# Square root, transposed copy and router products one round later in the attention loop

### What is the reference?

```python
h = _L0_tok_ref(x, L0_tok_embed_weight, 512)          # 64 sequences x 256 tokens, 68 words, width 128
h = h + _L0_attn_ref(_layernorm(h, axis=-1), L0_attn_attention_weights)
h = h + _L0_ffn_ref(_layernorm(h, axis=-1), L0_ffn_router_w, ...)   # 8 experts, top 2
h = h + _L1_attn_ref(_layernorm(h, axis=-1), ...)     # state-space part
h = h + _L1_ffn_ref(_layernorm(h, axis=-1), ...)
...
def _L0_attn_ref(lstm_out, attention_weights):
    proj = jnp.einsum('bsd,de->bse', lstm_out, attention_weights)
    scores = jnp.tanh(jnp.einsum('bsd,btd->bst', proj, lstm_out))
    attn = jax.nn.softmax(scores, axis=-1)
    return jnp.einsum('bst,btd->bsd', attn, lstm_out)
...
    logits = xf @ router_w                # in _L0_ffn_ref
    gate_vals, idx = jax.lax.top_k(logits, K)
```

### Which lines change?

In ACT's loop the square root moves from round k-1 to round k-2 and the copy of the transposed rows from k-3 to k-4; in PE's loop the router products move from k-4 to k-5. Each of the two loops has one round more at its end. DVE, POOL and SP keep their order.

```diff
@@ PE
-            for k in range(B // GA + 4):
+            for k in range(B // GA + 5):
                 if k < B // GA:
                     pe.wait_ge(S["at_w"], k + 1)
                     wait_past(pe, "at_c", k - 1)
...
-                if k >= 4:
-                    if k == 4:
+                if k >= 5:
+                    if k == 5:
                         pe.wait_ge(S["w_trc"], 3)
-                    logits_of(k - 4)
+                    logits_of(k - 5)
@@ ACT
-            for k in range(B // GA + 3):
+            for k in range(B // GA + 4):
                 if k < B // GA:
                     wait_past(act, "at_num", k - 1)
                     for j in range(GA):
                         last = a.activation(weighted[:, k % 2, j, :], lne[:, :], ACT.Copy, scale=counts[:, k * GA + j:k * GA + j + 1])
                     last.then_inc(S["at_w"], 1)
-                if 0 <= k - 1 < B // GA:
-                    act.wait_ge(S["at_ss"], k)
-                    a.activation(sdv_h[:, (k - 1) % 4, :], ssq[:, (k - 1) % 4, :], ACT.Sqrt, bias=eps_ln[0:V, :], scale=1.0 / D).then_inc(S["at_sd"], 1)
-                if k >= 3:
-                    act.wait_ge(S["at_t"], k - 2)
-                    a.copy(hT[:, (k - 3) * GA * V:(k - 2) * GA * V], bank[(3, 7)[(k - 3) % 2]][:, 0:GA * V]).then_inc(S["at_s"], 1)
+                if 0 <= k - 2 < B // GA:
+                    act.wait_ge(S["at_ss"], k - 1)
+                    a.activation(sdv_h[:, (k - 2) % 4, :], ssq[:, (k - 2) % 4, :], ACT.Sqrt, bias=eps_ln[0:V, :], scale=1.0 / D).then_inc(S["at_sd"], 1)
+                if k >= 4:
+                    act.wait_ge(S["at_t"], k - 3)
+                    a.copy(hT[:, (k - 4) * GA * V:(k - 3) * GA * V], bank[(3, 7)[(k - 4) % 2]][:, 0:GA * V]).then_inc(S["at_s"], 1)
```

### Where does the old version spend its time?

One profiled execution on the slowest core, in us unless ns is written; L12 is line 12 of the kernel. 1 busy time (PEld: TensorE's weight loads), 2 busy tenths in 40 slices (PEclk: granted clock), 3 DMA queues, 4 the chain that ended last, 5 costly groups with the idle time before them and its releaser, 6 DMA issues. The chain is left out here.

```text
span 1185.0 us, 27412 instructions
## 1 busy us (share of the span) xinstructions
PE 963.9 (81%) x6319; PEld 838.2 (71%) x6319; DVE 967.1 (82%) x2670; ACT 656.9 (55%) x1886; POOL 841.7 (71%) x1179
## 2 busy tenths in 40 slices
PE   7355357999941135999999999999999999995998
PEld 4133357999940024889899999999999999994665
DVE  7655774777757753899999999999999999997897
ACT  6223104555522222677777777777777777773544
POOL 5344105777737741899999999999999999995443
PEclk9999999999985555999999999999999999997999
DMA  8011109999844430000000000000000000000233
GB/s 224 24 52 48 29 17 334 330 335 346 317 139 125 131 108 8 22 19 21 17 17 17 17 17 19 18 20 17 17 17 17 17 20 20 18 14 3 80 97 106
DMA packets 85746, 95.31 MB, mean 80 GB/s; under 512 B 9347, under 2 KB 70701, under 8 KB 85709
## 3 DMA queue, kind: packets, MB, share of 16 engines
q1 hardware_dynamic: 80908, 85.05, 22.2%
q0 software_dynamic: 4800, 9.84, 3.4%
HBM read 25.37 MB, written 24.90 MB: 42 GB/s over the span
## 5 line engine op out<-in xcount | busy, mean ns | idle before, releaser
L1463 DVE SCALAR_TENSOR_TENSOR late<-bank,tap_col,late 128x255 f32<-128x255 f32 (+2 forms) x384 | 154.9, 473 | 0.0
L519 POOL DMA_INDIRECT early<-xd,slot_row x82 | 79.0, 963 | 68.6 <-DVE slot_row L1317 49.8
L1453 DVE SCALAR_TENSOR_TENSOR late<-bank,tap_col,late 128x255 f32<-128x255 f32 (+2 forms) x192 | 92.1, 480 | 12.5 <-ACT late L1107 7.9
L519 POOL DMA_INDIRECT early<-yd,pos_u x68 | 64.4, 947 | 30.4 <-issue 13.1
L600 POOL TENSOR_TENSOR late<-late 128x512 f32<-128x512 f32 x64 | 81.7, 1276 | 5.5 <-DVE late L1501 3.9
L772 PE MATMUL bank<-ident,early 128*128 128x128 f32 x34 | 15.7, 460 | 80.7 <-ACT xT L1046 66.2
L747 PE MATMUL bank<-down_w,early 128*128 128x128 f32 x656 | 79.7, 275 | 0.0
L1023 ACT ACTIVATE early<-bank,up_w 128x256 f32<-128x256 f32 x164 | 68.7, 473 | 19.6 <-PE bank L737 19.5
L642 POOL TENSOR_TENSOR late<-arena,trib_bc 128x512 f32<-128x512 f32 x32 | 42.2, 1322 | 51.8 <-DVE late L1550 48.4
L747 PEld LDWEIGHTS bank<-down_w,early 128*128 128x128 f32 x656 | 76.5, 192 | 0.0
L612 POOL TENSOR_TENSOR late<-late 128x512 f32<-128x512 f32 x64 | 66.7, 1043 | 8.0 <-DVE late L1430 5.1
(11 more groups left out here) (293 smaller groups left out, 3451.2 us busy)
## 6 DMA issues: line engine op xcount, KB each, us to landing
up_w<-arena SPq DMA_DIRECT2D x41, 514.0 KB
down_w<-arena SPq DMA_DIRECT2D x41, 448.0 KB, 4.6
out<-late SPq DMA_DIRECT2D x32, 256.0 KB, 2.3
rows_r<-sd SPq DMA_DIRECT2D x64, 102.0 KB
yd<-early SPq DMA_DIRECT2D x41, 128.0 KB, 4.0
sd<-up_w SPq DMA_DIRECT2D x34, 128.0 KB
late<-late SPq DMA_DIRECT2D x64, 64.0 KB, 1.9
hd<-down_w SPq DMA_DIRECT2D x16, 136.0 KB
```

Source lines behind the costliest of these rows:

```text
L519: g.indirect_dma_start(out=dst, out_offset=None, in_=src, in_offset=bass.IndirectOffsetOnAxis(ap=rows, axis=0)).then_inc(S[sem], 16)
L1453: v.scalar_tensor_tensor(out=acc[:, s, 2, j:T], in0=P_BC[:, 0:T - j], scalar=tap_col[:, 2, TAPS - 1 - j:TAPS - j], in1=acc[:, s, 2, j:T], ...
L1463: v.scalar_tensor_tensor(out=acc[:, s, n, j:T], in0=P_X[:, n * T:(n + 1) * T - j], scalar=tap_col[:, n, TAPS - 1 - j:TAPS - j], in1=acc[:, ...
```

### How long did it take before?

| what | value |
|---|---|
| time, median of 3 runs | 1187.54 us (1184.79 to 1188.48) |
| profiled execution, its span (the one time recorded of it) | 1185.0 us |
| PE busy | 963.9 us (81%) |
| DVE busy | 967.1 us (82%) |
| ACT busy | 656.9 us (55%) |
| POOL busy | 841.7 us (71%) |
| the 16 rounds, first scaling to the start of the last one | 37.8 to 118.5 us |
| DVE's first instruction after the last router product | 129.34 us |

### Did it help?

Faster: a run takes 2.9% less time than it did.

The changed kernel takes 1151.21 us (median of 4 runs, 1150.13 to 1154.21), against 1187.84 us before (4 runs): a ratio of 0.9706, 95% interval 0.9687 to 0.9726, which is 34.9 us less by the ratio, between 32.5 and 37.2 by its interval; the two medians lie 36.6 us apart. The profiled execution took 1154.21 us, with a span of 1152.4 us; the busy time of the engines is nearly what it was.

What follows compares the result with a forecast made beforehand. The prediction took the kernel to be bound, where the change acts, by a three-engine latency loop of 5.62 us a round. Savings of 27.6 + 4 - 1 = 31 us from 1187.5 gave 1156.5, forecast as 1157 us, range 1150 to 1167.

Steps and rivals of the forecast that it cites:

- The direction: Whole kernel: faster by over 0.3% at chance 0.95, within 0.3% at 0.03, slower at 0.02.
- What bounded the loop: Loop over rounds of four sequences: latency through ScalarE, TensorE and VectorE, 5.62 us a round, spanning two rounds after the change.
- The second wait: Within a round, transposes for normalised rows or copy for transposes closes the loop again at 5.62 us; 1188.5 us in all.
- The pace afterwards: Steady rounds after the change: 3.3 us each, set by TensorE, 2.3 us less than before.
- the hand-over: TensorE's round: a short addition to the 3.18 us from product to router products' end, giving 3.3 us.
- the busiest engine sets the pace: Loop after the change: latency falls to 2.81 us a round, so TensorE at 3.18 us paces, VectorE needing 2.78 us.
- Twelve steady rounds: Middle of the 16-round loop: 12 intervals, each 2.3 us shorter, save 27.6 us.
- The start: First rounds, filling the pipe: about 4 us saved, as the third scaling no longer waits for a root.
- The end: Loop's tail: router products come one round later, three groups left behind the last transposes instead of two, about 1 us more.
- The routing, the gathers and the experts: After the loop: routing waits for the last router product and gathers for routing, so the 31 us should reach the end.
- VectorE against GpSimd: Loop after the change: more overlap might stretch both engines to 3.8 us a round, losing about 6 us of the gain.

### Why the prediction came out near, and which terms were mis-sized

The forecast was 1157 us, in a range of 1150 to 1167; the changed kernel took 1151.21 us. The direction and the mechanism held, two terms of the sum were too small, and the claim about what paces the loop afterwards was only nearly right.

**What bounded the loop.** The prediction said that no engine was full and that a chain of ScalarE's scaling, TensorE's product, VectorE's combination (the division and the added embedding) and reduction (the sum of the squares) and ScalarE's square root closed within one round of 5.62 us, because the root stood ahead of the next scaling in ScalarE's order. That is the main cause, and it was shown: with the root alone moved one round later, the kernel took 1163.01 us against 1186.44, 23.4 us less, at 4.07 us a round; with copy and router products moved and the root left in place, 1187.64 us at 5.63 us a round. As long as the root stood there, nothing else gained. The chain closes through two engines' orders: the reduction that this root needs is of the round before, and it stands behind the new round's combination in VectorE's order.

**The second wait.** The prediction named the copy's wait for the transposes only as a way in which the loop might close again, at 5.62 us a round and with nothing gained. The wait was there, but its price was wrong: with the root alone moved, the loop closes through scaling, product, transposes and copy at 4.07 us, with ScalarE idle 2.33 us a round for the transposes, and 23.4 us are gained even so. Moving the copy too opens that loop, for the other 11 to 12 us. What this move is worth could not be read from the waiting it showed: the copy showed almost no wait before (1.9 us in all sixteen rounds, against 33.1 us once the root alone was moved), as the root's longer wait in front of it hid it.

**The pace afterwards.** The prediction took 3.3 us a round: 3.18 us from the start of the product to the end of the router products, and 0.12 for the hand-over. The changed kernel takes 37.15 us for 12 rounds, 3.10 us each on average (3.01 and 3.14 in turn, but for the first ones and one of 3.44 with six router products in place of four). This is the step that was mis-sized: no hand-over has to be added to the 3.18, since the next product starts 0.15 us before the end recorded for the router products (67.48 against 66.67 + 0.96). TensorE's own round is then 3.01 us, which the kernel reached once its transposes were moved a further round. The sentence that the busiest engine sets the pace left out 0.13 us in every other round, when the transposes wait for VectorE's rows. The profile's ends of matmuls are modelled, so start to start is the surer reading. The Trainium skill says in "Perfetto Trace Analysis", under "Per-instruction lifecycle: what the profiler-reported window actually captures", that a matmul's reported end is an estimate; the overlap of 0.15 us here agrees.

**The terms of the sum.** Twelve steady rounds: 27.6 us predicted, 67.47 - 37.15 = 30.3 us measured. The start: about 4 us predicted, 5.3 us measured (the fourth product begins at 46.08 instead of 51.48 us, less 0.06 us by which the two profiles are shifted). The end: 1 us more predicted, 0.83 us measured (11.22 against 10.39 us from the last product to the routing). Together 34.8 us against the 31 predicted. The routing, the gathers and the experts then follow 34 to 35 us earlier, as was said. The ratio of the runs, 0.9706, is 34.9 us, with an interval of 32.5 to 37.2, so the loop's 34.8 accounts for the result; that the two medians lie 36.6 us apart is within the interval.

**What the prediction did not ask.** Whether all three moves were needed. With root and copy moved and the router products left where they were, the rounds are the same and the loop's end is 0.9 us shorter in the trace (10.3 us); the kernel took 1151.60 us, the same within the intervals. The router products' move is the part of the change that costs.

**VectorE against GpSimd.** The prediction allowed for the two engines stretching each other to 3.8 us a round; that did not come. VectorE's normalised rows take 1.08 us beside GpSimd, but they did so before as well, since the two already overlapped there (0.69 us for the last one, when GpSimd is done); the combination, which is newly beside GpSimd, kept 340 ns a piece.

On order, the Trainium skill says in "TensorE: Matmul & The Clock Gate", under "Architectural detail: the array is 16× 32×32, not 1× 128×128", that ScalarE and VectorE take their instructions strictly in order while TensorE can pull weight loads ahead of running matmuls. The traces agree: the root held the scaling behind it for 3.88 us a round although the scaling needed nothing of it, and the transposes' first weights were loaded 0.9 us after a product's start, during it, where they did not have to wait.

### What carries over to other kernels?

When every engine has idle time in a loop over rounds, write down for each engine what its first instruction of the next round stands behind, and follow the waits until they come back: an instruction that belongs to a later step of an earlier round, placed ahead of the work that starts the next one, ties the round to the sum of latencies. Moving it one round later costs nothing in work; but list the next-longest loop too, for it caps the gain (here 4.07 us a round with one move, 3.10 with two). Move only what waits: root and copy put off cost nothing at the loop's end (10.3 us from the last product to the routing against 10.4), the router products put off cost 0.9 us there, and the transposes a further 0.5.

### What did the runs show of the hardware?

At 3.1 us a round the issue of the stores takes longer. SyncE's issue of a store took 0.24 us in the steady rounds at 5.62 us a round, and still at 4.07 us with the root alone moved; in the changed kernel it starts there and is between 0.8 and 1.7 us from 67 us on (timeline):

```profile
53.82 0.24 SPq L404 DMA_DIRECT2D xd<-early  x1
...
57.64 1.00 SPq L401 DMA_DIRECT2D hd<-down_w  x1
...
67.03 1.66 SPq L401 DMA_DIRECT2D hd<-down_w  x1
```

It cost the changed kernel nothing that shows: GpSimd, which reuses the stores' buffers, waited for VectorE only. With the transposes moved a round further as well, at 3.01 us a round, GpSimd did wait for stores (waits between 58 and 82 us: engine, line <- releaser: us in total, times, longest us):

```profile
POOL early L512 <- DVE down_w L1235: 3.6, 8, 0.5
POOL down_w L514 <- DMA xd<-early: 2.0, 3, 0.9
```

So the stores may be the next limit of this loop; no run shows them as one. Why their issue takes longer was not tried.
